# Last stage of a four-stage layer kernel: where the expert weights are split and where the routed sums stand

## The diff under test

ScalarE and VectorE take one expert weight in each of the steps 1 to 5 (0 to 4), behind that step's hidden block, and the three others behind step 5. VectorE splits the hidden block of step 1 ahead of `place_tokens` and no longer behind it. The exponential and `weigh`, which turn the router's scores into weights, move from steps 1 and 2 to step 5. At the end `add_routed(0)` and `add_routed(1)` stand behind the hidden splits of steps 9 and 10, and the second half of the shared sums comes last, behind `add_routed(2)` and `add_routed(3)`; the counts that release the stores move with them.

```diff
@@ scalar
-            expert_hi(0)
-            expert_hi(1)
             for H in range(1, SFT + EARLY):
                 if H > 1:
                     silu(H)
-                if H + 1 < E1:
-                    expert_hi(H + 1)
                 hidden_hi(H)
-                if H == 1:
+                if H < SFT:
+                    expert_hi(H - 1)
+                if H == SFT - 1:
                     act.wait_ge(rel_ready, 1)
                     act.activation(rel[:, :, :], rel[:, :, :], ACT.Exp)
                     act.activation(rel2[:, :], rel2[:, :], ACT.Exp).then_inc(exp_ready, 1)
+                    for e in range(SFT - 1, E1):
+                        expert_hi(e)
...
@@ vector
             choose()
+            hidden_lo(1)
             place_tokens()
-            hidden_lo(1)
-            expert_lo(0)
-            expert_lo(1)
             for H in range(2, SFT + EARLY):
                 gate(H)
-                if H < E1:
-                    expert_lo(H)
+                if H == 2:
+                    expert_lo(0)
                 hidden_lo(H)
-                if H == 2:
+                if H < SFT:
+                    expert_lo(H - 1)
+                if H == SFT - 1:
                     weigh()
+                    for e in range(SFT - 1, E1):
+                        expert_lo(e)
                 if H == SFT - 1:
-                    add_shared(0)
+                    add_shared()
...
             def add_routed(j):
                 dve.wait_ge(fetched[j], 16)
-                dve.wait_ge(half_added, 4 + 4 * (j // 2))
+                if j < 2:
+                    dve.wait_ge(half_added, 4)
...
             for H in range(SFT + EARLY, STEPS):
                 gate(H)
                 hidden_lo(H)
-            add_routed(0)
-            add_routed(1)
-            add_shared(1)
-            add_routed(2)
-            add_routed(3)
+                if H < STEPS - 1:
+                    add_routed(H - SFT - EARLY)
+            for j in range(2, 4):
+                add_routed(j)
+            dve.wait_ge(proj_done, 2 * SFT)
+            for t in range(4):
+                i = 4 + t
+                ins = dve.scalar_tensor_tensor(k.X[:, i, :], y[t // 2][:, (t % 2) * D:(t % 2) * D + D], sg[:, i:i + 1], k.X[:, i, :], ALU.mult, ALU.add)
+                if t % 2 == 1:
+                    ins.then_inc(x_done, 1)
```

More of the change, by code:

```diff
@@ L1802, in weigh, with add_shared @@
                 link(dve.tensor_scalar(sg[:, :], sg[:, :], k.tg[:, 3:4], None, ALU.mult))
-            def add_shared(half):
-                dve.wait_ge(proj_done, (half + 1) * SFT)
+            def add_shared():
+                dve.wait_ge(proj_done, SFT)
                 for t in range(4):
-                    i = 4 * half + t
+                    i = t
                     dve.scalar_tensor_tensor(k.X[:, i, :], y[t // 2][:, (t % 2) * D:(t % 2) * D + D], sg[:, i:i + 1], k.X[:, i, :], ALU.mult, ALU.add)\
@@ L1890, in add_routed @@
                         ins = dve.scalar_tensor_tensor(k.X[:, i, :], got[:, 2 * i + k_, :], w[:, k_, i:i + 1], k.X[:, i, :], ALU.mult, ALU.add)
-                    if k_ == 0:
+                    if k_ == 0 or j >= 2:
                         link(ins)
-                ins.then_inc(x_done, 1)
+                if j < 2:
+                    ins.then_inc(x_done, 1)
             for H in range(SFT + EARLY, STEPS):
```

## The computation

```python
router = xf @ gate_w.T
probs = softmax(router, axis=1)
top_p, top_i = top_k(probs, 2)
combine = zeros((n, E)).at[arange(n)[:, None], top_i].set(top_p)
h = silu(einsum('nc,efc->enf', xf, expert_fc1)) * einsum('nc,efc->enf', xf, expert_fc2)
y = einsum('ne,enc->nc', combine, einsum('enf,ecf->enc', h, expert_proj))
shared = silu(xf @ shared_fc1.T) * (xf @ shared_fc2.T) @ shared_proj.T
y = y + sigmoid(xf @ shared_gate_w.T) * shared
...
x = x + tanh(g_ffn[1]) * _L1_ffn_ref(_layernorm(x), ...)
```

## Baseline

| what | value |
|---|---|
| time, median of 3 runs (lowest to highest) | 886.56 us (885.59 to 889.42) |
| the profiled execution: its own time | 889.73 us |
| the profiled execution: its span | 888.0 us |
| granted clock of TensorE, mean over the span | 0.923 |
| TensorE matmul busy | 684.0 us (77% of the span) |
| VectorE busy | 586.4 us (66%) |
| ScalarE busy | 421.6 us (47%) |
| GpSimd busy | 442.8 us (50%) |

### One profiled run, no edit

One profiled execution on the slowest core, in us unless ns is written; L12 is line 12 of the kernel. 1 busy time (PEld: TensorE's weight loads), 2 busy tenths in 40 slices (PEclk: granted clock), 3 DMA queues, 4 the chain that ended last, 5 costly groups with the idle time before them and its releaser, 6 DMA issues. The chain is left out here.

```text
span 888.0 us, 13198 instructions
## 1 busy us (share of the span) xinstructions
PE 684.0 (77%) x3670; PEld 557.1 (63%) x3670; DVE 586.4 (66%) x1245; ACT 421.6 (47%) x1168; POOL 442.8 (50%) x638
## 2 busy tenths in 40 slices
PE   1027684998892357799989999989999897758995
PEld 1014332776771346688778887778888775647993
DVE  5988632232231336888899888988778995737755
ACT  1004263222220246667767777677777742514421
POOL 1400771332244579777777776667666510441440
PEclk9998887999997568999999999999999997879998
DMA  8355396698776823143342233333313212341323
GB/s 347 149 210 202 134 347 241 203 286 273 253 233 251 299 82 116 61 155 131 131 155 96 80 115 128 131 131 132 105 39 118 73 48 103 126 135 49 120 62 124
DMA packets 70260, 137.05 MB, mean 154 GB/s; under 512 B 6941, under 2 KB 49711, under 8 KB 68528
## 3 DMA queue, kind: packets, MB, share of 16 engines
q1 hardware_dynamic: 62000, 120.06, 39.1%
q0 software_dynamic: 4944, 12.61, 3.9%
q10 hardware_dynamic: 3248, 3.56, 1.2%
HBM read 92.26 MB, written 44.87 MB: 154 GB/s over the span
## 5 line engine op out<-in xcount | busy, mean ns | idle before, releaser
L1020 ACT ACTIVATE prob<-score_bank,neg_max 128x512 f32<-128x512 f32 x128 | 87.6, 684 | 16.1 <-DVE neg_max L1181 15.6
L1181 DVE TENSOR_REDUCE neg_max<-score_bank 128x1 f32<-128x512 f32 x128 | 87.3, 682 | 8.0 <-PE score_bank L903 7.9
L911 PE MATMUL prob_bank<-ident,prob 128*128 128x128 f32 x512 | 77.5, 274 | 1.0 <-DVE probT1l L1187 1.0
L911 PEld LDWEIGHTS prob_bank<-ident,prob 128*128 128x128 f32 x512 | 64.5, 142 | 18.8 <-issue 1.6
L1277 POOL TENSOR_TENSOR rope_c<-raw_q,cos_q 128x512 f32<-128x512 f32 x32 | 41.6, 1299 | 59.5 <-PE pt_bank L894 55.6
L707 DVE TENSOR_TENSOR ehid<-eup,egate 128x256 f32<-128x256 f32 x32 | 13.6, 425 | 83.7 <-ACT egate L686 83.7
L1210 DVE SCALAR_TENSOR_TENSOR X<-out_bank,inv,X 128x256 f32<-128x256 f32 x128 | 61.4, 480 | 6.2 <-PE out_bank L936 3.9
L656 PE MATMUL eup<-exT,w 128*128 128x256 f32 x256 | 65.0, 400 | 0.3 <-ACT exT L683 0.2
L361 POOL DMA_INDIRECT xbuf<-b_h,b_send x32 | 34.9, 1091 | 60.1 <-DVE b_send L502 50.6
L686 ACT ACTIVATE egate<-eup 128x256 f32<-128x256 f32 x32 | 12.3, 383 | 89.8 <-PE eup L656 89.8
L1281 POOL TENSOR_TENSOR roped<-rope_c,rope_s 128x512 f32<-128x512 f32 (+1 forms) x48 | 53.0, 1104 | 3.8
(11 more groups left out here) (468 smaller groups left out, 2193.8 us busy)
## 6 DMA issues: line engine op xcount, KB each, us to landing
arena<-wparts SPq DMA_DIRECT2D x16, 1536.0 KB, 6.9
c_wo<-wparts SPq DMA_DIRECT2D x16, 1024.0 KB, 5.4
wparts<-b_parts SPq DMA_DIRECT2D x16, 640.0 KB, 3.4
xbuf<-zeros SPq DMA_DIRECT2D x8, 1024.0 KB, 16.0
w<-in_w SPq DMA_DIRECT2D x32, 256.0 KB, 3.8
ex<-xbuf SPq DMA_DIRECT2D x32, 256.0 KB, 4.3
ybuf<-ey SPq DMA_DIRECT2D x32, 256.0 KB, 3.1
wall<-in_attention_w SPq DMA_DIRECT2D x4, 1280.0 KB, 11.0
```

What stands on the lines that cost most here:

```text
L911: ins = pe.transpose(prob_bank[T % 2][:, c * P:(c + 1) * P], prob[T % 4][:, c * P:(c + 1) * P], k.ident[:, :])
L1020: act.activation(prob[T % 4][:, :], score_bank[T % 2][:, :], ACT.Exp, bias=neg_max[:, i:i + 1], accum_out=total[:, i:i + 1]).then_inc(m.ex ...
L1181: dve.tensor_reduce(neg_max[:, T % RING:T % RING + 1], score_bank[T % 2][:, :], AX, ALU.max, negate=True).then_inc(m.bias_ready, 1)
```

## A guess before measuring

VectorE and its waits were taken to set the pace in the shared expert's first half. From 886.56 us, 6.5 for the middle and 2.9 for the end came off: 877.2 us, 8 times in 10 from 874.5 to 881.0.

## On the chip

The edit saved 1.1% of the run time.

The changed kernel took 879.19 us, median of 5 runs (877.53 to 885.83), beside 889.42 us, median of 5 runs of the kernel before (885.59 to 896.76). The ratio is 0.9885, 95% interval 0.985 to 0.9919: the change takes 1.15% of the time away, 10 us by this ratio, 7 to 13 by its interval. The forecast was 877.2 us. The profiled execution of the changed kernel is the longest of its five, 885.83 us.

A forecast was written before the change was run, and what follows sets the result against it.

The forecast's parts named there:

- the end: Behind the last steps: two routed sums (3.49 us) leave the tail, gate 11 slips about 0.55 us; gain 2.9 us.
- the middle: From the router's logits to step 5's products: the register load, second half and routed tiles start about 6.5 us earlier.
- the stretch between: Second half and routed tiles, behind the register load: start about 6.5 us earlier, with no gain of their own in the sum.
- Places 0.4 us later: Steps 1 and 2: places end near 765.4 us, block 2's split near 768.1 instead of 773.70, 5.6 us earlier.
- The fourth weight's load: Ahead of block 2: ScalarE cannot round it, as the fourth expert's rounding stands first, its weight 4.09 us on its way.
- One split for each step: Steps 2 to 5: one fits beside TensorE's roughly 4.2 us; step 5's split starts near 778.5 us instead of 784.99.
- the lower clock behind a gap of 2.5 us: Ahead of block 2's products: TensorE may fall to its lower clock, giving back some 2 us; not in the sum.
- The register wait: Behind step 5, 7.66 us with VectorE nearly idle: the last three splits and the exponential lie in it, with slack.

## Afterwards

### Why the prediction was right, and where a term missed

The kernel became 1.15% faster, 879.19 us where 877.2 had been forecast. Lengths below are counted within one trace from VectorE's read of the router's logits, the last event that the change cannot reach. The main cause is the order of VectorE's and ScalarE's work between the router's logits and the register load, with the block of step 1 split ahead of the places, each later block rounded ahead of the next weight, and one expert split in each step: it lets the products of step 5, behind which the registers are loaded, start 23.39 us after that read instead of 28.19, a gain of 4.80 us. The second cause is the end, 3.13 us. What lies between the two shrank by 0.48 us in sum.

That the time came near its forecast does not bear out every step. The forecast took 6.5 us for the middle and 2.9 for the end, 9.4 in all; the pieces of the traces add up to 8.41. The middle gained 1.7 us less than forecast, the end 0.2 more, and by luck the stretch between, put at nothing, gave 0.5. The timed runs, with 7 to 13 us, cannot tell 8.4 from 9.4, and the median of the kernel before, from which the forecast started, itself moved from 886.56 us in three runs to 889.42 in five.

- *Places 0.4 us later, step 2 held until about 10.6 us behind the read: 5.6 us gained there.* Measured 0.31 and 5.72. This step held. It needs block 1's new place and the new order of the weights together. With block 1's split alone moved ahead, step 5's products came 2.45 us later than before and the time did not change (ratio 1.0007, 0.9972 to 1.0042), for ScalarE still waited 7.2 us for a weight ahead of block 2, and TensorE, idle for 7.87 us, came back at half its clock. With all of the change but that line, 1.58 us were gained at that point. The whole change gives 4.80.
- *The fourth weight's load is what block 2 waits for.* True of the kernel before, and only one of its holds. With ScalarE rounding the block ahead of the weight and nothing else changed, step 5's products started 2.32 us earlier, some 1.3 of it by an earlier return of the clock; with block 1 moved ahead as well they started 0.71 us earlier, since then VectorE's three splits held block 2 and TensorE, idle for 5.00 us, came back at half its clock. The order that puts a split behind each hidden block removes that hold too.
- *One split for each step fits beside TensorE's work, step 5's split loses the one ahead of it and starts 6.5 us earlier.* By this, step 2's products to step 5's should have taken some 11.1 us instead of 12.0. This is the term that missed: the stretch took 12.90 us, and 4.80 us were gained. Step 2's products and step 4's up took 2.04 and 3.96 us, where at full clock, in the trace before, they had taken 1.68 and 2.80: 1.5 us of the 1.8 that are missing. The forecast had told of the lower clock behind a gap of 2.5 us as a risk, at some 2 us, but left it out of the sum. The gap was 2.09 us and the clock did fall, 0.50 granted from 774 to 777 us. The Trainium skill, "TensorE: Matmul & The Clock Gate", Part 1, says that the throttled state is the default and activity releases it; the trace agrees in so far as the lower clock follows the gap, but it came over 1 us after the work had resumed. That the gap alone brought it is not shown: in the kernel with the new end alone a gap of 2.01 us at the same place was followed by 1.00.
- *Is the clock the whole of that miss?* Nearly. With only block 1's split put back behind the places, TensorE had no gap ahead of step 2's products, 1.00 was granted up to step 5's, and the stretch took 11.32 us, 1.58 less than with the whole change. The other 0.2 us lie in step 5. The forecast had read from the trace before that the expert split held the hidden split back by 1.2 us, but ScalarE's rounding of that block ended only 0.35 us ahead of it; from step 5's gate to its hidden split the change gained 0.57 us, from 1.94 to 1.37. Moving the first expert split behind block 2's, with the rest as changed, is no remedy: 1.00 was granted through steps 2 to 5, and still they took 12.62 us, as VectorE's splits then held gates back, and the lower clock came up in the first routed tiles instead. From the read to the end this kernel was 0.13 us shorter than the changed one.
- *The register wait has room for three splits and the exponential, with slack.* It had room for two of the three splits. The last split ended at 795.31 us, 0.6 us behind the start of step 6's up: its weight was loaded only once an earlier split, ending at 787.22, had freed the buffer. No cost came of it, since gate 6 started only at 800.87, behind 3.99 us of idle time of VectorE.
- *The end gains 2.9 us: 3.49 us of sums leave it, a later gate takes 0.55 back.* Measured 3.13; gate 11 came 0.2 us later against step 6's products. With the new end alone the same piece fell by 3.08 us, from 28.17 to 25.09.
- *The stretch between is unchanged.* It shrank by 0.48 us, and with unchanged code (the new end alone) by 1.1 us. Step 6 to 8's ups to the first routed product took 14.57 us in place of 13.47, the routed tiles 49.78 in place of 51.34: the lower clock behind the register wait lasted longer in the ups, while the first routed tiles had 1.00 where 0.74 was granted before. These offset each other and show no effect of the change: in the five kernels with the old order of the expert splits the ups took 13.47 to 14.32 us, in the three with the new order 13.00 to 14.57, and the routed tiles 49.77 to 51.34 in either.

What stays open: the exponential and the weights of the router moved too, and no run moved them by themselves. In the trace before TensorE had no idle time ahead of step 3's products, the next that stand behind them.

### What to carry to other kernels

A piece of work without hurry (a weight's rounding or split) that stands ahead of one that TensorE waits for can cost its own length and, where it waits itself, that wait as well: in the kernel before ScalarE stood 7.20 us waiting for a weight, and block 2, gated at 769.20 us, was rounded only at 772.33, behind it. Look for such pairs on every engine of the loop at once: here the rounding ahead of the weight alone gained 2.32 us of 4.80, and block 1's split ahead of the places alone lost 2.45, since the freed time became an idle gap of TensorE in front of the next hold. And judge a change of 1% by lengths within one trace, from the last event that it cannot reach: that event alone moved by 9 us among these eight kernels.

### What the runs showed of the hardware

The lower clock is not a cost that goes away with the gap that brought it. Behind 4.8 us of idle time ahead of step 1's products short matmuls were back nearly 6 us after the restart in the kernel before and some 3 us after it in the kernel with the new end alone, with the same code in that stretch. Behind the same gap the up took 1.3 us less in the kernel of before with ScalarE's rounding ahead of the weight than in the changed kernel with block 1's split put back behind the places. A gap of 2.09 us ahead of step 2's products was followed by a stretch at 0.50; gaps of 2.01, 1.58 and 0.86 us in the same place were followed by 1.00, so the length of the gap does not tell it. The Trainium skill, "TensorE: Matmul & The Clock Gate", Part 1, says that the point at which the clock rises varies by 500 ns either way from run to run; these traces agree that it varies, but by some 2.5 us.

The load of 23 offsets into TensorE's registers took 9.28 to 9.34 us from step 5's products to step 6's up in seven of the eight kernels. It took 9.94 us in the other, the changed kernel with the first expert split behind block 2's, whose one load instruction at the start took 3.23 us where the changed kernel's took 2.56.
